# Expert weights split into their two parts once and kept in DRAM, instead of at every use

## The edit

A new DRAM tensor holds, for each of the 34 experts, five pieces (gate, up, tails, down head, down tail), each with its high and low part side by side. The pieces are made in the two 4-bit feed-forward stages: each pair of tiles there also loads three raw pieces (two with the first tile, one with the second), splits them on ScalarE and VectorE and stores them from ScalarE's queue. The expert stage loads the pieces, 256 KB each, straight into TensorE's operands; the high copies, the subtractions and the raw buffers are gone there. Each operand has one buffer, and the loads are issued in the order in which TensorE finishes with the operands. In the 4-bit stage the high part of the next gate/up tile is also copied right after the activation instead of after the split of h. Finally, ScalarE's table sets are loaded by hand: one at the start of a stage, and in the second attention also around the square root of each chunk.

```diff
+PIECE, PIECES = 256, 5
+SPLIT_STEPS = 2 * NCH * (T0 // 2)
+SPLIT_SIZES = (2, 1)
...
-def feed_forward(nc, k, tag, rows, w_gu, w_dn, func):
+def feed_forward(nc, k, tag, rows, w_gu, w_dn, func, expert_raw, expert_split):
...
+        ex_raw = [ctx.enter_context(nc.sbuf_tensor(f"ex_raw{i}_{tag}", [P, z, PIECE], F32)) for i, z in enumerate(SPLIT_SIZES)]
+        ex_split = [ctx.enter_context(nc.sbuf_tensor(f"ex_split{i}_{tag}", [P, z, 2, PIECE], F32R))
+                    for i, z in enumerate(SPLIT_SIZES)]
+        ex_in, ex_high_done, ex_low_done, ex_stored = (sems(name) for name in
+                                                       ("ex_in", "ex_high_done", "ex_low_done", "ex_stored"))
...
+                            sp.wait_ge(ex_low_done[b], n)
+                            sp.dma_start(ex_raw[b][:], expert_raw[b][n - 1]).then_inc(ex_in[b], 16)
...
                         for b in range(2):
+                            gu_low_part(first + h + 1, b)
                             dn_low_part(first + h, b)
-                            gu_low_part(first + h + 1, b)
...
+                nc.scalar.preload_act_table(func)
+
                 def gu_high_part(n, b):
                     act.wait_ge(gu_in[b], 16 * n)
                     act.wait_ge(gu_done[b], n)
@@ -485,13 +503,25 @@
                     act.wait_ge(down_done[b], n)
                     nc.scalar.activation(dn_high[b][:], dn_raw[b][:], ACT.Copy).then_inc(dn_high_done[b], 1)
 
-                def values(n, b):
+                def values(n, b, more=True):
                     act.wait_ge(gu_done[b], n + 1)
                     act.wait_ge(prod_done[b], n)
                     nc.scalar.activation(acted[b][:], gate[b], func).then_inc(acted_done[b], 1)
+                    if more:
+                        gu_high_part(n + 1, b)
                     dn_high_part(n, b)
+                    expert_high(n, b)
                     act.wait_ge(prod_done[b], n + 1)
                     nc.scalar.activation(h_high[b][:], prod[b][:], ACT.Copy).then_inc(h_high_done[b], 1)
+
+                def expert_high(n, b):
+                    act.wait_ge(ex_in[b], 16 * n)
+                    act.wait_ge(ex_stored[b], 16 * n)
+                    nc.scalar.activation(ex_split[b][:, :, 0], ex_raw[b][:], ACT.Copy).then_inc(ex_high_done[b], 1)
+
+                def expert_store(n, b):
+                    act.wait_ge(ex_low_done[b], n + 1)
+                    act.dma_start(expert_split[b][n - 1], ex_split[b][:].bitcast(F32)).then_inc(ex_stored[b], 16)
 
                 with act.Fori(0, NCH) as c:
                     first, last = begin(c)
@@ -500,9 +530,12 @@
                     with act.Fori(0, pairs - 1) as h:
                         for b in range(2):
                             values(first + h, b)
-                            gu_high_part(first + h + 1, b)
+                            expert_store(first + h, b)
                     for b in range(2):
-                        values(last, b)
+                        values(last, b, more=False)
+                        expert_store(last, b)
+                for b in range(2):
+                    act.wait_ge(ex_stored[b], 16 * (NCH * (run + 1) * pairs + 1))
 
...
                     nc.vector.tensor_tensor(prod[b][:], acted[b][:], up[b], ALU.mult).then_inc(prod_done[b], 1)
+                    dve.wait_ge(ex_high_done[b], n + 1)
+                    nc.vector.tensor_tensor(ex_split[b][:, :, 1], ex_raw[b][:], ex_split[b][:, :, 0].bitcast(F32),
+                                            ALU.subtract).then_inc(ex_low_done[b], 1)
...
-        gu_raw, gu_high, gu_low = ([sb(f"{name}{j}", [P, KT, P], dt) for j in range(3)] for name, dt in
-                                   (("gu_raw", F32), ("gu_high", F32R), ("gu_low", F32R)))
-        dn_raw = sb("dn_raw", [P, 2, 2, HID])
-        dn_high, dn_low = sb("dn_high", [P, 2, HID], F32R), sb("dn_low", [P, 2, HID], F32R)
+        gu = [sb(f"gu{j}", [P, 2, KT, P], F32R) for j in range(3)]
+        dn = [sb(f"dn{i}", [P, 2, HID], F32R) for i in range(2)]
...
-                k.prime(sp, gu_high_done, gu_split, gu_done, dn_high_done, acted_done, prod_done, h_high_done, h_split,
-                        down_done, y_added)
-                k.prime(sp, dn_split, weighted, by=2)
-                sp.wait_ge(cleared, 1 + run)
-                parity = sp.alloc_register(f"parity_{tag}")
+                k.prime(sp, gu_done, acted_done, prod_done, h_high_done, h_split, down_done, y_added)
+                k.prime(sp, weighted, by=2)
+                parity, last_expert = sp.alloc_register(f"parity_{tag}"), sp.alloc_register(f"last_expert_{tag}")
+
+                def gate_up_piece(j, e, n):
+                    sp.wait_ge(gu_done[j], n)
+                    sp.dma_start(gu[j][:].rearrange("p i k z -> p i (k z)").bitcast(F32), w_split[e, j]
+                                 ).then_inc(gu_in[j], 16)
+
+                def down_piece(i, n):
+                    e = sp.snap(last_expert, min_val=0, max_val=EX - 1)
+                    sp.wait_ge(down_done[i], n)
+                    sp.dma_start(dn[i][:].bitcast(F32), w_split[e, 3 + i]).then_inc(dn_in[i], 16)
+
                 for c in range(NCH):
                     first, number = first_of(sp, c), number_of(sp, c)
 
@@ -578,21 +620,20 @@
                         n = before if alone else sp.snap(before + 1)
                         e = sp.value_load(k.plan[0:1, bass.ds(c * EX + h, 1)], min_val=0, max_val=EX - 1)
                         sp.reg_alu(parity, n, 1, ALU.bitwise_and)
-                        slot, landed = sp.snap(parity, min_val=0, max_val=1), None if alone else sp.snap(16 * before)
-                        for j in range(3):
-                            if not alone:
-                                sp.wait_ge(gu_split[j], n)
-                            sp.dma_start(gu_raw[j][:], w_gu[e, j]).then_inc(gu_in[j], 16)
+                        slot = sp.snap(parity, min_val=0, max_val=1)
+                        gate_up_piece(0, e, n)
+                        gate_up_piece(1, e, n)
                         if not alone:
-                            sp.wait_ge(w_in, landed)
+                            sp.wait_ge(w_in, 16 * before)
                             sp.wait_ge(weighted[1], n)
                         sp.dma_start(w_all[:, bass.ds(slot, 1)], w_rows[bass.ds(e, 1), c].to_broadcast([P, CH]).unsqueeze(1)
                                      ).then_inc(w_in, 16)
                         if not alone:
-                            sp.wait_ge(dn_in, landed)
-                            sp.wait_ge(dn_split, n)
-                        sp.dma_start(dn_raw[:, bass.ds(slot, 1)], w_dn[bass.ds(e, 1)].rearrange("e p k h -> p e k h")
-                                     ).then_inc(dn_in, 16)
+                            down_piece(0, before)
+                        gate_up_piece(2, e, n)
+                        if not alone:
+                            down_piece(1, before)
+                        sp.reg_mov(last_expert, e)
 
                     if c == 0:
                         load(first, 0, alone=True)
@@ -602,6 +643,9 @@
                         before = last_of(sp, c - 1)
                         with sp.Fori(0, number) as h:
                             load(before + h, h)
+                last = last_of(sp, NCH - 1)
+                down_piece(0, last)
+                down_piece(1, last)
...
                         pool.wait_ge(w_in, 16 * n)
+                        pool.wait_ge(weighted[1], n + 1)
...
-                    pool.wait_ge(dn_high_done, n + 1)
-                    pool.wait_ge(weighted[1], n + 2)
-                    nc.gpsimd.tensor_tensor(dn_low[:].unsqueeze(1), dn_raw[:, bass.ds(n & 1, 1)],
-                                            dn_high[:].bitcast(F32).unsqueeze(1), ALU.subtract).then_inc(dn_split, 1)
...
-                        pe.wait_ge(gu_split[j], n + 1)
+                        pe.wait_ge(gu_in[j], 16 * n)
                         pe.wait_ge(freed, n)
                         for kt in range(KT):
-                            w, w_low = gu_high[j][:, kt, 0:m], gu_low[j][:, kt, 0:m]
+                            w, w_low = gu[j][:, 0, kt, 0:m], gu[j][:, 1, kt, 0:m]
                             nc.tensor.matmul(out[0:m, :], w, k.xn_high[:, kt, cols], start=kt == 0, stop=False)
                             nc.tensor.matmul(out[0:m, :], w, k.xn_low[:, kt, cols], start=False, stop=False)
...
-                    pe.wait_ge(dn_split, n + 2)
+                    pe.wait_ge(dn_in[0], 16 * n)
...
-                def gu_high_part(n, j):
-                    act.wait_ge(gu_in[j], 16 * n)
-                    act.wait_ge(gu_done[j], n)
-                    nc.scalar.activation(gu_high[j][:], gu_raw[j][:], ACT.Copy).then_inc(gu_high_done[j], 1)
+                nc.scalar.preload_act_table(ACT.Silu)
...
-                def turn(n, more):
-                    gates(n, 0)
-                    if more:
```

(85 more changed lines are left out.)

9 lines of the change are left out of this document (4 added, 5 removed).

## What the kernel has to compute

```python
x = x + 0.5 * ffn0(ln(x))     # gate, up: 256 -> 2048, tanh-gelu(gate) * up, down: 2048 -> 256
x = x + attn0(ln(x))
x = x + 0.5 * ffn0(ln(x))
x = x + 0.5 * ffn1(ln(x))     # 32 experts of width 176, 6 for each token, and 2 shared ones
x = x + attn1(ln(x))
x = x + 0.5 * ffn1(ln(x))

# ffn1
g = jnp.einsum('th,ehm->etm', xf, gate_w)
u = jnp.einsum('th,ehm->etm', xf, up_w)
eo = jnp.einsum('etm,emh->eth', jax.nn.silu(g) * u, down_w)
routed = jnp.einsum('te,eth->th', combine, eo)
shared = jax.nn.silu(xf @ sh_gate_w) * (xf @ sh_up_w) @ sh_down_w
```

## Where the time went without the edit

| | |
|---|---|
| time, median of 3 runs | 3283.75 us (3283.11 to 3297.75) |
| profiled execution, its time and its span | 3281.14 us, 3279.3 us |
| TensorE busy | 2751.8 us (84%) |
| VectorE, ScalarE, GpSimd busy | 2139.0 (65%), 2008.4 (61%), 1164.8 us (36%) |
| granted TensorE clock, mean | 0.956 |
| moved by DMA | 237.40 MB, mean 72 GB/s |

### Its profile

The page is one execution under the profiler, slowest core; times in us unless marked ns, Lnnn a source line. Parts: engine busy times, 40 slices in busy tenths (PEclk is TensorE's granted clock), DMA queues, the critical chain, the costliest instruction groups (busy, mean ns, idle before and its releaser), DMA issues. The chain is left out here.

```text
span 3279.3 us, 51583 instructions
## 1 busy us (share of the span) xinstructions
PE 2751.8 (84%) x13056; PEld 2165.7 (66%) x13056; DVE 2139.0 (65%) x2937; ACT 2008.4 (61%) x3911; POOL 1164.8 (36%) x977
## 2 busy tenths in 40 slices
PE   0599979889887999488888879989899894888887
PEld 0477757777775777266666657768687672666665
DVE  9433358678673333588888747657475665888887
ACT  2366647667674665277777556666666552777775
POOL 5344412222233444155555331211313111555554
PEclk9899989999998999699999989999999996999999
DMA  5133211011011332144433220111112000434333
GB/s 161 56 92 92 86 34 37 27 32 34 26 35 56 91 91 69 30 120 123 123 119 121 74 69 26 52 38 35 54 32 63 27 22 27 123 119 122 121 122 113
DMA packets 177671, 237.40 MB, mean 72 GB/s; under 512 B 21405, under 2 KB 111645, under 8 KB 177181
## 3 DMA queue, kind: packets, MB, share of 16 engines
q1 hardware_dynamic: 175456, 230.64, 23.6%
q10 hardware_dynamic: 2176, 6.29, 0.5%
HBM read 227.91 MB, written 8.95 MB: 72 GB/s over the span
## 5 line engine op out<-in xcount | busy, mean ns | idle before, releaser
L615 POOL TENSOR_TENSOR acted_f<-acted_f,w_all_f 128x512 f32<-128x512 f32 x254 | 329.1, 1295 | 527.6 <-ACT acted_f L698 303.8
L735 DVE TENSOR_TENSOR gu_low_f<-gu_raw_f,gu_high_f 128x256 fp32r<-128x256 f32 x381 | 384.6, 1034 | 160.4 <-ACT gu_high_f L689 158.7
L1152 POOL TENSOR_TENSOR wi_low_a<-w_in_a,wi_high_a 128x256 fp32r<-128x256 f32 (+1 forms) x98 | 101.7, 1038 | 525.3 <-ACT wi_high_a L1391 525.3
L1422 ACT ACTIVATE probs_a<-probs_a,minus_peak_a 128x256 f32<-128x256 f32 (+1 forms) x512 | 239.2, 470 | 26.7 <-DVE minus_peak_a L1568 26.7
L1152 POOL TENSOR_TENSOR wo_low_a<-w_out_a,wo_high_a 128x256 fp32r<-128x256 f32 x128 | 120.7, 943 | 352.8 <-ACT wo_high_a L1396 352.8
L512 DVE TENSOR_TENSOR prod_f<-acted_f,banks 128x512 f32<-128x512 f32 x128 | 88.0, 688 | 227.7 <-ACT acted_f L491 227.7
L649 PE MATMUL bank<-h_high_f,dn_high_f 128*128 128x512 f32 x254 | 110.4, 435 | 119.4 <-DVE h_low_f L750 119.4
L640 PE MATMUL banks<-xn_low_f,gu_high_f 128*128 128x512 f32 x508 | 199.2, 392 | 0.0
L639 PE MATMUL banks<-xn_high_f,gu_high_f 128*128 128x512 f32 x508 | 198.9, 392 | 0.0
L641 PE MATMUL banks<-xn_high_f,gu_low_f 128*128 128x512 f32 x508 | 198.4, 391 | 0.0
L417 POOL TENSOR_TENSOR gu_low_f<-gu_raw_f,gu_high_f 128x512 fp32r<-128x512 f32 x128 | 171.7, 1343 | 73.2 <-ACT gu_high_f L481 73.2
(11 more groups left out here) (292 smaller groups left out, 8839.1 us busy)
## 6 DMA issues: line engine op xcount, KB each, us to landing
gu_raw_f<-in_ffn_gu SPq DMA_DIRECT2D x381, 128.0 KB, 2.0
gu_raw_f<-ffn_weights SPq DMA_DIRECT2D x128, 256.0 KB, 2.6
w_all_f<-combine_rows SPq DMA_DIRECT2D x127, 256.0 KB, 3.6
dn_raw_f<-in_ffn_down SPq DMA_DIRECT2D x127, 256.0 KB, 3.5
dn_raw_f<-ffn_weights SPq DMA_DIRECT2D x128, 128.0 KB, 2.0
w_out_a<-in_attn_o SPq DMA_DIRECT2D x128, 128.0 KB, 2.1
w_qk_a<-in_attn_qk SPq DMA_DIRECT2D x64, 256.0 KB, 2.6
w_in_a<-in_attn_q SPq DMA_DIRECT2D x66, 128.0 KB, 2.0
```

The source lines that it names most:

```text
L615: nc.gpsimd.tensor_tensor(acted[i][z].unsqueeze(1), acted[i][z].unsqueeze(1), w_all[z, bass.ds(n & 1, 1)], ALU.mult).then_inc(weighted[i], 1)
L735: nc.vector.tensor_tensor(gu_low[j][:], gu_raw[j][:], gu_high[j][:].bitcast(F32), ALU.subtract).then_inc(gu_split[j], 1)
L1152: nc.gpsimd.tensor_tensor(low, raw, high.bitcast(F32), ALU.subtract).then_inc(done, 1)
L1422: last = nc.scalar.activation(row, row, ACT.Exp, bias=minus_peak[b][:, i, s:s + 1], accum_out=total[b][:, i, s:s + 1])
```

## Timing with the edit

Run time went up by 9.9%.

The changed kernel takes 3611.74 us (median of 4 runs, 3607.99 to 3615.19), where the kernel before takes 3284.27 us beside it. The ratio is 1.0987, with a 95% interval of 1.0955 to 1.1018: 10% slower.

What follows compares the result with a forecast made beforehand. It took expert turns to be bound by VectorE's weight splits and 4-bit stages by TensorE: 3284 - 95 (experts) + 20 (4-bit stages) - 10 (table loads) = 3199 us, between 3145 and 3262 us 8 times in 10.

Steps and rivals of the forecast that it cites:

- the added split and store fit in the steady loop: 4-bit stages: TensorE-bound, ScalarE and VectorE half idle, so added work costs nothing except at chunk ends and final stores.
- 20 us for both stages: 4-bit stages: charge for splits standing ahead of the next gate/up split at eight chunk ends, and final stores landing.
- the chain from gate to h should fit well inside the 6.4 us: Expert stages: without the weight splits, gate to h fits in the 6.4 us TensorE is busy with other matmuls.
- turns of 6.6 to 6.8 us and 95 us of gain: Expert stages: turn length expected after loads take some gain back, from 7.44 us; 95 us credited.
- ideal gain: Expert stages: 127 turns at 1.0 us saved each, about 127 us, before the loads take some back.
- The wait ahead of the down head: Expert stages: TensorE loses about 1.0 us a turn where VectorE's low part of h ends last; 119.4 us counted.
- six or so: Expert stages: VectorE's subtractions a turn, three of them weight splits that the change removes.
- 0.75 was forecast: Expert stages: DMA share expected to rise from 0.40 at 122 GB/s to about 0.75, with 240 GB/s at 6.4 us.
- The 10 us credited for table loads: Chunk starts, layernorms and second attention: table loads that leave them give back about 10 us.
- The strongest way to the other side: Expert loads served one each 1.25 us: 7.5 us turns, no expert gain, slower 4-bit stages, near 3310 us; no separate chance.

## Looking back

### Why the prediction was wrong

The forecast was 3199 us, 85 us faster; the kernel became 327 us slower, 3611.74 us.

**Main cause.** In the 4-bit stages the change moved one piece of work and added none with it: ScalarE copies the high part of the next gate/up tile right after the activation instead of at the end of the tile's work, and GpSimd subtracts that tile's low part ahead of the down tile's instead of behind it (the early split). SyncE's queue holds the loads in the order gate/up, down, raw expert piece of one tile, then gate/up of the next. A down load must wait until GpSimd has made the low part of the down tile that is in the buffer. That low part now stands behind the gate/up low part, and so behind ScalarE's early copy, and the copy waits for its gate/up load. The gate/up load of the next tile stands in the queue behind the down load, and the next copy waits for it in turn: a ring of 7.5 us a tile where TensorE needs 4.1. Both 4-bit sublayers went from 314 and 315 to 491 and 492 us, 353 us together.

Three kernels show that this is the cause. The early split alone, put into the kernel before, took 3547.15 us, with 4-bit sublayers of 445 us. The changed kernel with the split put back late took 3305.9 us with all its expert splits and stores, with sublayers of 341 us. And with the early split kept but the loads issued in the order of use (and the order in the expert stages mended), the kernel took 3142.19 us, with 4-bit sublayers of 311 us. ScalarE's copy and GpSimd's subtraction were always moved together, so what either does alone is not shown.

In the changed kernel a 4-bit sublayer takes 491 us, and with the early split alone 445. The traces show where these 46 us lie: in the first sublayer one gate/up load follows the other by 7.05 us on average, against 6.34, and 0.64 of the 0.71 us lie between the down load and the gate/up load behind it (1.52 against 0.88), where the raw expert load is issued. Moving that load to ScalarE's queue did not win them back: the kernel took 3638.92 us, and the gate/up copy then came 4.0 us after its load was issued instead of 3.0.

The granted TensorE clock was 0.85 to 0.94 in windows of these stages where it was 0.97 to 0.98 before, and matmuls of the gate/up group took 484 ns on average instead of 391. The clock's two levels are 2.4 and 1.2 GHz. It does not set the length of the ring, which holds no matmul: with the early split alone the clock was 0.87 between 150 and 220 us and 0.97 between 350 and 410 us, and TensorE did 2.7 matmuls a us in both. The Trainium skill ("TensorE: Matmul & The Clock Gate", Part 1: The HAM clock gate) says that "the default state is throttled, and activity releases the throttle". The trace agrees in that the clock is lower in the 4-bit stages in which TensorE idles, and was 1.00 between 150 and 400 us once the loads were issued in the order of use.

**The step that failed for the 4-bit stages.** The prediction said that "the added split and store fit in the steady loop". It asked for busy time: ScalarE and VectorE half idle, room for the copies. That was true, and the splits do fit (311 us with them). What it left out, with no term in its sum, was the moved copy, which adds no work at all: it charged 20 us for both stages, and they lost 353. The move was in the diff, and its effect is on which wait stands ahead of which in streams that keep their order. The Trainium skill says of these streams, in "PSUM — Partial Sum Buffer" (Engine vs sequencer instructions), that "ScalarE/VectorE/GpSimdE queues are strict FIFO", and in "DMA: Bandwidth & Descriptors" (Anatomy of one DMA — SWDGE (gpsimd) path) that a semaphore wait of a DMA is done by the sequencer that issues it. The traces agree. In the changed kernel ScalarE stood from 350.66 to 354.69 at the copy whose load had not landed, and made the copy of h behind it only at 355.83, though VectorE had ended the product at 351.38. And with the raw expert loads moved to ScalarE's queue (the kernel took 3638.92 us), the gate/up load was still issued at 353.75, right behind the down load at 353.22, which itself came 0.16 us after GpSimd's subtraction had ended.

**The step that failed for the experts.** The prediction said that "the chain from gate to h should fit well inside the 6.4 us", and forecast turns of 6.6 to 6.8 us and 95 us of gain. The experts gained 36. The chain of one half is 3.7 us and fits. But ScalarE's new order starts the second half only after the copy of h of the first, so a turn holds two such chains in a row: 7.31 us, against 7.44 before. With the second activation ahead of the first copy of h, and nothing else changed, the turn took 6.40 us, which is TensorE's own time, and the kernel 3511.27 us instead of 3611.74. The two expert sublayers took 1022 us instead of 1150 before: the gain of the change in the experts, once not held back, is 128 us, against the 127 us of the prediction's ideal gain.

**What the prediction had right, or sized wrongly.** The wait ahead of the down head did go: 119.4 us of idle time before it became 8.8. The reading behind it, that VectorE's weight splits are what goes, was right, though they are three of five subtractions a turn and not of "six or so". The prediction credited 95 us instead of 127, for fear that six 256 KB loads a turn would not be served in time. They were: with turns of 6.40 us the DMA engines moved 239 GB/s at a share of 0.77 (0.75 was forecast; the 0.40 at 122 GB/s, scaled to 240, gives 0.79), and the loads landed in a median of 3.1 us for gate/up and 3.6 us for down, inside the 5 us there were. The 20 us charged for chunk ends and final stores did not show: with the loads in order of use the 4-bit sublayers took 311 us, 3 to 5 less than before, splits, stores and all. With both orders mended (the loads of the 4-bit stages in order of use, and both activations of a turn ahead of the copies of h in the experts) the kernel is 142 us faster than the one before (3284.06 to 3142.19). The 10 us credited for table loads were not measured alone; the second attention, one of the places named for them, took 821.6 us after the change and 821.2 before.

The strongest way to the other side was put at too slow loads, with 3310 us. The time did end on the other side, and by another way.

### What to carry to other kernels

When an instruction is moved forward in one engine's program, follow what it waits for back to the queue that issues it, and look at what stands ahead of it there and what that waits for in turn. If the path comes back to the same engine, its length in us is a lower bound of the period, whatever the busy shares are. Where one engine serves two halves of a turn that each pass through other engines and come back, let it start both before it finishes either; here the turn went from 7.31 to 6.40 us by that.

A stage in which nothing is busy most of the time can be such a ring: here the engines were at 33 to 70% and the DMA share at 0.44. One turn of the timeline, read from release to release until it closes, finds it.

### What the runs showed of the hardware

With ScalarE's order in the expert stages changed, six 256 KB loads every 6.40 us from one queue, 239 GB/s with a DMA share of 0.77, hardly delayed TensorE, busy 98% of the stretch: the gate/up loads landed in a median of 3.1 us, against 3.0 us at 215 GB/s. Loads of the combine rows, one row of 2 KB spread to all partitions, took 3.6 us before at 121 GB/s, and 3.8 us both at 215 and at 239 GB/s.

The first attention took 583.8 us in the profiled execution of the changed kernel and 568.8 before. Most of these 15 us lie in its last 400 us (770 to 1178 us, before 590 to 986), where the granted clock was 0.95 instead of 0.97 and TensorE was busy 363.72 us instead of 352.39 with 2150 and 2142 matmuls. In its first 53 us the clock was 0.71 against 0.81, but it was 0.71 with the early split alone too, and that attention took 570.8 us. With only the ScalarE order of the expert stages changed, which comes later in the program, the same attention took 568.9 us. So these 15 us are not an effect of the change; why the clock was lower there stayed open. They count in the 327 us, and in the 100 us between the changed kernel and the one with the new ScalarE order, of which the expert sublayers have 92.
